# Sixteen-head attentions: loads within the first one, queries in quarters, values placed by a cyclic identity, second batch's rows in token steps

**Trace summary.** The page is one execution under the profiler, slowest core; times in us unless marked ns, Lnnn a source line. Parts: engine busy times, 40 slices in busy tenths (PEclk is TensorE's granted clock), DMA queues, the critical chain, the costliest instruction groups (busy, mean ns, idle before and its releaser), DMA issues. The chain is left out here.

```text
span 1071.8 us, 17910 instructions
## 1 busy us (share of the span) xinstructions
PE 972.5 (91%) x6268; PEld 824.5 (77%) x6269; DVE 610.7 (57%) x1272; ACT 486.9 (45%) x731; POOL 275.5 (26%) x260
## 2 busy tenths in 40 slices
PE   5899989989999999877788979979998999999996
PEld 3687878868888888555567768858786699999996
DVE  5685859971122222678798799858585622222221
ACT  2544432111111111678676587364453465656661
POOL 3000010032444442261005211210000244444442
PEclk8899999999999999988999799989999899999999
DMA  5600022014666754002000010027013422233332
GB/s 143 194 23 21 21 63 97 20 46 146 200 178 187 211 161 83 25 1 79 1 1 2 1 40 1 1 55 293 20 60 101 141 44 45 48 49 49 49 46 28
DMA packets 67814, 79.67 MB, mean 74 GB/s; under 512 B 12656, under 2 KB 52171, under 8 KB 67755
## 3 DMA queue, kind: packets, MB, share of 16 engines
q1 hardware_dynamic: 54123, 60.27, 17.1%
q0 software_dynamic: 13632, 18.62, 10.4%
HBM read 60.73 MB, written 17.83 MB: 73 GB/s over the span
## 5 line engine op out<-in xcount | busy, mean ns | idle before, releaser
L2981 PEld LDWEIGHTS ps<-room,xn_sb 128*128 128x128 f32 x1248 | 145.6, 192 | 2.7 <-issue 0.8
L2981 PE MATMUL ps<-room,xn_sb 128*128 128x128 f32 x1248 | 146.3, 275 | 0.6 <-issue 0.6
L269 POOL TENSOR_TENSOR norm_vec<-norm_vec,powers 128x4 f32<-128x4 f32 (+3 forms) x27 | 28.7, 1064 | 370.0 <-DVE norm_vec L263 369.1
L3050 ACT ACTIVATE xn_sb<-w_L_ffn_w 128x1024 f32 x78 | 82.2, 1058 | 21.2 <-DVE f_te L3147 11.2
L2934 POOL DMA_INDIRECT out_x<-f_yo,f_give x39 | 62.0, 1589 | 111.3 <-DVE f_yo L3179 93.9
L3173 DVE TENSOR_TENSOR room<-room,ps 128x512 f32<-128x512 f32 x39 | 26.8, 687 | 109.5 <-PE ps L2981 109.5
L2287 PE MATMUL ps<-b_room,room 128*128 128x256 f32 x384 | 85.6, 380 | 3.7 <-DVE room L2677 1.6
L2677 DVE TENSOR_TENSOR room<-room,ps 128x1024 f32<-128x1024 f32 x24 | 29.3, 1220 | 104.0 <-issue 78.1
L2287 PEld LDWEIGHTS ps<-b_room,room 128*128 128x128 f32 x384 | 72.6, 190 | 14.1 <-issue 1.8
L2493 ACT ACTIVATE room<-ps 128x1024 f32<-128x1024 f32 x24 | 24.6, 1025 | 115.9 <-PE ps L2267 115.9
L2244 POOL DMA_INDIRECT acc_rows<-f_eo,f_idx x32 | 52.4, 1637 | 94.6 <-DVE f_eo L2703 51.3
(11 more groups left out here) (388 smaller groups left out, 2057.5 us busy)
## 6 DMA issues: line engine op xcount, KB each, us to landing
w_L_ffn_w<-in_L_ffn_w SPq DMA_DIRECT2D x24, 512.0 KB, 8.9
b_room<-in_L_ffn_Wg SPq DMA_DIRECT2D x16, 512.0 KB
b_room<-in_L_ffn_Wu SPq DMA_DIRECT2D x16, 512.0 KB
b_room<-in_L_ffn_Wd SPq DMA_DIRECT2D x16, 512.0 KB, 6.2
xn_rows<-xn_sb SPq DMA_DIRECT2D x8, 512.0 KB, 2.9
x_sb<-in_x SPq DMA_DIRECT2D x4, 512.0 KB, 6.4
xn_sb<-in_L_ffn_w SPq DMA_DIRECT2D x2, 1024.0 KB, 8.6
x_sb<-acc_rows SPq DMA_DIRECT2D x4, 512.0 KB, 5.7
```

The source lines that it names most:

```text
L2981: m = pe.matmul(ps[:, banks[p], f * P:(f + 1) * P], wb[p][:, n, i, f * P:(f + 1) * P], xsT[p][:, i * P:(i + 1) * P], start=(i == 0), stop= ...
L3050: act.activation(wb[p][:, n, :, :], w[:, e, :, :], ACT.Copy).then_inc(w_sb, 1)
```

**Old kernel.**

| what | value |
| --- | --- |
| median of 3 runs (lowest to highest) | 1072.26 us (1070.95 to 1076.65) |
| the profiled execution's own time | 1073.49 us |
| its span in the trace | 1071.8 us |
| PE busy over the span | 972.5 us (91%) |
| DVE / ACT / POOL busy | 610.7 / 486.9 / 275.5 us |
| mean granted PE clock, share of full | 0.96 |
| first attention: first value multiplication | 46.39 us from the start |
| last attention: begin, first and end of the value multiplications | 692.7, 720.5, 814.8 us |
| ACT's copy of two turned tiles out of PSUM (L517) | 592 ns |
| PE granted clock from 40 to 45 us | 0.50 |

**Task.**

```python
def sixteen_heads(xn, ctx, mask=None):        # layers 0 and 3; ctx is 2 x 77 x 256, H = 16, HD = 16
    qh = heads(xn @ Wq.T + bq)                # xn = layernorm(x)
    kh, vh = heads(ctx @ Wk.T + bk), heads(ctx @ Wv.T + bv)
    attn = softmax(where(mask == 0, -inf, qh @ kh.T * HD ** -0.5))
    return (attn @ vh).reshape(2, 1024, 256) @ Wo.T + bo
# layer 0 has biases and the mask, layer 3 has neither
x = x + tanh(g_xattn[i]) * attention_i(layernorm(x), ctx)
x = x + tanh(g_ffn[i]) * ffn_i(layernorm(x))
```

**Change tried.** The first block of the program is gone: its loads, constants and turning of the context are done within the first attention's block (class `Opening`), with the mask and the output weights loaded ahead of the third and fourth quarter of x. `vblk` is filled on PE: for each of its ten parts one multiplication with a cyclic identity (`K.again`) brings the values to their partitions in PSUM, and DVE multiplies them with the ownership pattern into `vblk`. The first batch's queries are projected in quarters of 256 tokens, the first scores right after the first quarter. The second batch's rows are normalised on ACT and turned in token steps 1 to 4. For the last attention the first batch's rows are normalised on POOL during the ternary layer (`EarlyRows`). ACT's row loop for tiles 8 to 15 is spread over token steps 0 to 3.

```diff
--- before.py
+++ after.py
+class Opening:
...
+    def sync(self, sp):
+        K, ins = self.K, self.ins
+        sp.dma_start(K.ctx_nat[:, :, :], ins["ctx_1024"].rearrange("b k d -> k b d")).then_inc(self.ctx_in, 16)
+        sp.dma_start(K.gate[:, :, :], ins["gates"].partition_broadcast(P)).then_inc(self.gate_in, 16)
+        self.quarter(sp, 0)
+        for loads, sem in (self.first, self.second, self.third):
+            for dst, src in loads:
+                sp.dma_start(dst, src).then_inc(sem, 16)
+        self.quarter(sp, 1)
+        dst, src, sem = self.mask_load
+        sp.dma_start(dst, src).then_inc(sem, 16)
+        for dst, src in self.rest[0]:
+            sp.dma_start(dst, src).then_inc(self.rest[1], 16)
+        for q in range(2, 4):
+            self.quarter(sp, q)
...
+        pool.tensor_copy(K.again[:, :, :], K.ident[0:L, 0:L].unsqueeze(1).broadcast_to([L, 3, L])).then_inc(self.again, 1)
+        pool.wait_ge(const, 10 + 2 * CHUNKS)
...
+    def tensor(self, pe):
+        K = self.K
+        pe.wait_ge(self.const, 8)
+        pe.wait_ge(self.ctx_in, 16)
+        for b in range(B):
+            for k in range(KT):
+                m = pe.transpose(K.ps[:, 0, (k * B + b) * L:(k * B + b + 1) * L],
+                                 K.ctx_nat[:, b, k * P:(k + 1) * P], K.ident[0:L, 0:L])
+        m.then_inc(self.tr, 1)
+        pe.wait_ge(self.turned, 1)
+
...
+        for t in range(lo, hi):
+            pool.tensor_scalar(K.xn[:, t, :], K.x[:, t, :], nv[:, 3, t:t + 1], nv[:, 7, t:t + 1], ALU.subtract,
+                               ALU.mult).then_inc(done, 1)
+
     def on_dve(self, dve, lo, hi):
...
+class EarlyRows:
...
+    def __init__(self, nc, ctx, K):
+        self.norm = Rows(nc, ctx, K, "early_rows_", [(0, TB), (TB, NT)])
+        self.stat, self.rows = semaphores(nc, ctx, "early_rows_", "stat rows")
+
+    def first_moments(self, dve):
+        dve.wait_ge(self.stat, TB)
+        self.norm.moments(dve, 0)
+
+    def first_rows(self, pool):
+        self.norm.root(pool, 0)
+        pool.wait_ge(self.norm.s_pow, 1)
+        self.norm.on_pool(pool, 0, TB, self.rows)
...
+    HALF = NC // 2
+    SECOND = {1: 4, 2: 5, 3: 6, 4: 7}
...
             def _(sp):
-                def place_values():
-                    sp.wait_ge(s_vblk, 2)
-                    sp.wait_ge(s_vn, 1)
-                    for h, part, lo, hi in pieces:
-                        sp.dma_start(vblk[lo - part * P:hi - part * P, :, part, h - head0[part], 0:HD],
-                                     vnat[lo - h * L:hi - h * L, :, h * HD:(h + 1) * HD]).then_inc(s_put, 16)
-
-                if mask is not None:
-                    sp.dma_start(mi[:, :, :], mask.rearrange("(t p) k -> p t k", p=P)).then_inc(s_mask, 16)
-                place_values()
+                if first:
+                    opening.mask_load = (mi[:, :, :], mask.rearrange("(t p) k -> p t k", p=P), s_mask)
+                    opening.sync(sp)
                 for dst, src, sem in prefetch:
...
+                def first_queries(u):
+                    pe.wait_ge(s_turned, u + 1)
+                    for ct in range(KT):
+                        for k in range(KT):
+                            m = pe.matmul(ps[:, QB[u], ct * 256:(ct + 1) * 256], wq[:, k, ct * P:(ct + 1) * P],
+                                          K.xnT[:, k, 2 * u * P:(2 * u + 2) * P], start=(k == 0), stop=(k == KT - 1))
+                        m.then_inc(q_ps, 1)
+
+                def place_values():
+
+                    pe.wait_ge(s_vn, 1)
+                    pe.wait_ge(s_turned, 2)
+                    again = K.again[:, :, :].rearrange("l h k -> l (h k)")
+                    for part in range(NC):
+                        w, h = rows[part], head0[part]
+                        m = pe.matmul(ps[0:w, 6 + part // HALF, part % HALF * 96:(part % HALF + 1) * 96].rearrange("p (b c) -> p b c", b=B),
+                                      again[:, part * P % L:part * P % L + w], vnat[:, :, h * HD:(h + 3) * HD], start=True, stop=True)
+                        if part % HALF == HALF - 1:
+                            m.then_inc(s_vp, 1)
+
+                def turn_second(n):
+
+                    u = SECOND[n]
+                    pe.wait_ge(norm.by_act, ahead_rows + 2 * u - 6)
+                    pe.wait_ge(s_used, n + 3)
+                    for t in (2 * u, 2 * u + 1):
+                        for k in range(KT):
+                            m = pe.transpose(ps[:, 2 * k + t % 2, 0:P], K.xn[:, t, k * P:(k + 1) * P], K.ident[:, :])
+                    m.then_inc(s_tr, 1)
+
                 def queries(b, half, banks):
-                    pe.wait_ge(s_turned, 4 * b + 2 * half + 2)
...
+                if first:
+                    opening.tensor(pe)
+                    pe.wait_ge(*k_in)
+                    keys_of_context()
+                    pe.wait_ge(*v_in)
+                    values_of_context()
+                    turn_rows(0)
+                    turn_rows(1)
+                    pe.wait_ge(*q_in)
+                    pe.wait_ge(s_kt, KT)
+                    first_queries(0)
+                    pe.wait_ge(opening.identb, 1)
+                else:
+                    pe.wait_ge(*k_in)
+                    keys_of_context()
+                    turn_rows(0)
+                    turn_rows(1)
+                    values_of_context()
+                    pe.wait_ge(s_kt, KT)
+                    first_queries(0)
+                pe.wait_ge(s_kblk, KBLK)
+                scores(0)
                 pe.wait_ge(s_vn, 1)
-                turn_rows(0)
-                turn_rows(1)
-                pe.wait_ge(*q_in)
-                queries(0, 0, (0, 1))
+                first_queries(1)
+                if first:
+                    pe.wait_ge(opening.again, 1)
+                place_values()
                 turn_rows(2)
                 turn_rows(3)
-                pe.wait_ge(s_kblk, KBLK)
-                scores(0)
-                pe.wait_ge(s_kt, KT)
-                queries(0, 1, (4, 5))
                 scores(1)
-                for u in range(4, 8):
-                    turn_rows(u)
-                pe.wait_ge(*rest_in)
-                pe.wait_ge(s_turned, 8)
...
                 for n in range(NT):
                     if ahead is not None:
                         ahead.tensor_ready(pe, n)
+                    if n - 1 in SECOND:
+                        pe.wait_ge(s_turned, SECOND[n - 1] + 1)
                     if n == TB - 2:
                         pe.wait_ge(s_used, n + 2)
                         queries(1, 0, (0, 1))
                         queries(1, 1, (2, 3))
-                    elif n + 2 < NT:
+                    elif 0 < n < NT - 2:
                         scores(n + 2)
-                    if n == 0 and bo is not None:
-                        pe.wait_ge(s_gbo, 1)
+                    if n == 0:
+                        pe.wait_ge(q_sb, 4 * KT)
                     turn(n, (0, 1))
                     if n:
                         turn_heads(n - 1)
                     else:
-                        pe.wait_ge(s_put, 16 * len(pieces))
-                        pe.wait_ge(s_vn, 1)
+                        scores(2)
+                        pe.wait_ge(s_vblk, 3)
+                        if bo is not None:
+                            pe.wait_ge(*rest_in)
+                            pe.wait_ge(s_bvb, 1)
+                            for k in range(KT):
+                                m = pe.matmul(ps[:, 7, D:2 * D], bvb[:, k, :], wo[:, k, :], start=(k == 0), stop=(k == KT - 1))
+                            m.then_inc(s_bo, 1)
                     turn(n, (2,))
                     if n == TB - 2:
                         pe.wait_ge(s_kblk, KBLK + KT)
                         pe.wait_ge(q_sb, 8)
                         scores(n + 2)
                     values(n)
+                    if n in SECOND:
+                        turn_second(n)
                     if ahead is not None:
                         ahead.tensor(pe, n, s_used)
...
+                if first:
+                    opening.scalar(act)
+                    act.wait_ge(*k_in)
+                    copy_keys()
+                    copy_values()
+                    copy_rows(0)
+                    copy_rows(1)
                     act.wait_ge(*q_in)
-                copy_queries(0, 0, (0, 1))
+                    copy_first_queries(0)
+                    act.wait_ge(norm.s_shift, 1)
+                    norm.on_act(act, 4, 6)
+                    norm.on_act(act, 6, TB)
+                else:
+                    copy_keys()
+                    copy_rows(0)
+                    copy_rows(1)
+                    copy_first_queries(0)
+                    copy_values()
+                copy_first_queries(1)
+                exps(0)
                 copy_rows(2)
                 copy_rows(3)
-                act.wait_ge(norm.s_shift, 1)
-                norm.on_act(act, TB, TB + 4)
```

(162 more changed lines are left out.)

159 lines of the change are left out of this document (107 added, 52 removed).

**Outcome.** Faster: a run takes 1.4% less time than it did.

| | before | after |
| --- | --- | --- |
| median, in runs made side by side | 1071.88 us | 1056.68 us (1055.57 to 1058.06) |
| ratio, with its 95% interval | | 0.9857 (0.9830 to 0.9884) |
| span of the profiled execution | 1071.8 us | 1056.3 us |
| PE busy | 972.5 us (91%) | 968.4 us (92%) |
| mean granted PE clock | 0.96 | 0.968 |

The account below looks back on a forecast made before the run. PE was taken to set the pace in both token loops, with slack only in the openings. The terms 6.5 - 5.5 + 7.5 - 4.5 gave 4 us, plus a lean of some 3 us: 1065 us, range 1055 to 1073.

Parts of the forecast that it names:

- PE paces the loops, the openings have the slack: Both attentions: PE sets the pace once the token loop runs, and only their openings have slack.
- The first attention's opening: Start to first values of the first attention: first values near 40 instead of 46.4 us, 6.5 us gained.
- The first scores: First attention: one quarter of the queries, no later groups' moments and an earlier mask bring them about 7 us earlier.
- The forecast's 2 us for the border: First attention's opening: without the block border the keys start as soon as their weights land, some 2 us earlier.
- The lost clock: First attention's opening: PE's lost clock may shrink too, a lean to some 3 us more gain.
- The turns in the steps: Second batch's turns cost about 4.5 us per attention; statistics and moments add about 1 us of DVE in the first.
- The placement on PE: Before the first values: ten multiplications of 96 columns cost PE about 3 us, bounded from below by 2.33 us.
- The placement, "not on PE's path by itself": Value placement by 50 DMAs: this DMA work is not on PE's path by itself; no size given.
- The last attention's opening: Last attention: rows already normalised, no long wait or low clock; first values after 20.3 instead of 27.8 us, 7.5 gained.
- The slower way: Steps 0 to 4: loaded DVE falls behind, PE waits, gains are lost, near 1079 us; slower by over 0.5% 0.09.
- its clock part: Within the slower way, steps 0 to 4: PE waits for DVE and its clock falls again; no separate size.

**Why the prediction was right in direction and too small in size.**

The prediction said 1065 us, with a range of 1055 to 1073; measured were 1056.7 us against 1071.9 before. The direction held and the time lies at the low end of the range, but the gain is 15.2 us and not 7. The main cause of the gain is that PE waits less in the openings of the two attentions, and no longer works there at half speed. The first values of the first attention come 13.2 us earlier and those of the last 8.4 us earlier after its start, together 21.7 us. Of these, 12.6 us are time in which PE was idle, and 9.1 us are busy time, though the work is nearly the same (eight tiles' turns per attention, about 2 us, moved out, and 2.3 us of placement came in): the mean granted clock of the two openings was 0.85 and 0.88 before and is 1.00 in both. The token steps give back 6.8 us.

- **PE paces the loops, the openings have the slack.** Right. The loops did not get shorter, the openings did.
- **The first attention's opening, forecast as 6.5 us.** This is the term that failed: it measured 13.2. Two parts of it. The first scores were forecast 7 us earlier and came 10.7 earlier (17.79 instead of 28.53). In the kernel before two chains led to them. DVE started behind the block border, its statistics at 10.3 us, and worked through all sixteen tiles before it made the mask, ready at 28.5. PE was done with its own work at 26.8, after 5.85 us for the first half of the queries, mostly at half speed, against 3.60 us for the same work at full clock; the forecast had no term for this. In the changed kernel the mask is ready 12.3 us earlier and PE's own chain is 9.0 us shorter. The forecast's 2 us for the border are borne out: the keys start 2.1 us earlier, and with the border put back alone the first scores came 2.4 us later. How the rest divides between DVE's shorter queue and PE's is not shown, as neither was changed alone. From the first scores to the first values the forecast had about as much time as before, and it became 2.5 us less (15.4 instead of 17.9), though placement was added: the second batch's turned rows and their wait of 2.17 us are out of this stretch, and the clock stayed at 1.00 where it had been at 0.50 from 40 to 45 us.
- **The lost clock, forecast as "some 3 us more".** Named, but as a lean at the end of the sum and not as a price on each wait. With the second batch's rows turned ahead of the loop again, PE waited 5.5 us, ran at 0.50 behind it, and the kernel took 1078.5 us, 21.8 more than the changed one. With PE kept busy in those waits by transposes that nobody reads it took 1069.8. So about 8.7 of 21.8 us went with the clock. The Trainium skill says of the clock, in "TensorE: Matmul & The Clock Gate" (The HAM clock gate): "the default state is throttled, and activity releases the throttle." The trace agrees for the window from 40 to 45 us, at 1.00 with the waits filled and at 0.50 without. The window before it read 0.73 with PE busy for 4.26 of 5 us.
- **The turns in the steps, forecast as 4.5 us per attention and 1 us more on DVE in the first.** This term was too large in the first attention: 2.1 measured instead of 5.5. Each of steps 1 to 4 became only 0.4 us longer there, the turns themselves taking 0.62 us on PE, so hardly anything waited for the copies or for DVE's added statistics. For the last attention the size was right (4.7 measured). What the forecast missed is the other side. It booked the deferral as a cost, while the opening without it would have waited for DVE's and ACT's rows; undone alone, it costs 21.8 us.
- **The placement on PE, forecast as about 3 us.** It measured 2.31, as long as ten value multiplications with 51 columns (2.33), though it has 96: the forecast had scaled it up by its columns.
- **The placement, "not on PE's path by itself".** Right for the kernel before: with the placement moved to PE alone that kernel took 1080.9 us instead of 1072.7, with nothing gained. Wrong for the changed kernel: with the small DMAs put back alone it took 1081.0 us, since the 25 issues take 21 us in a row and PE then waits 5.9 and 10.9 us for them. A wait that is hidden before becomes the longest one once the others are taken away.
- **The last attention's opening, forecast as 7.5 us.** Nearly right (8.4). The forecast did not see that POOL's eight rows, 12.6 us, would hold back the root that DVE waits for at the end of the ternary layer, so that the block started 1.0 us later after PE's last work. With the rows normalised inside the attention again the kernel took 1061.0 us, so they are worth it.
- **The slower way, a kernel near 1079 us.** It did not come: DVE kept pace in steps 0 to 4. Of its clock part there was a little: in the last attention a stretch of steps 2 and 3 runs below full clock, and step 2 takes 7.6 us where step 3 takes 6.4.

What stays open: the single undone parts cost 24.3, 21.8, 6.4 and 4.4 us and their sum is far above 15.2, since the first two guard the same opening. How the gain divides among them is therefore not a sum that could be given. The 1.8 us gained behind the last attention and about 4 of the 6.4 us that the block border costs were not traced to a cause. Why the clock fell at the start of the last attention in all five traces with one part undone, and not in the changed kernel's own, is open too; it is worth some 1.6 us. The arrangement of queries in quarters, and DVE's order of statistics and mask, were not tried by themselves.

**What to carry to other kernels.**

Price every wait of PE in an opening twice: once for its length, and once for the work behind it at half the clock. Where turning the rows ahead cost 21.8 us here, about 8.7 went with the clock and 13 with the waits. When several producers feed one start, look for the longest chain of each (DMA issues, DVE's queue, ACT's rows) and not only for the one that ends last now: taking the DMAs away alone gained nothing here (1080.9 us against 1072.7), the whole change gained 15.2. Work whose inputs are late belongs behind the start, even when each piece then costs a little more.

**What the runs showed of the hardware.**

- 25 small DMAs between two SBUF tiles, 3 to 10 KB for the most, kept SP's queue for 21.2 to 21.4 us, 0.81 us each in the median. The 16 DMA engines were busy for 8% of the time meanwhile, so this rate and not the bytes set when the last landed.
- The clock fell during waits of 5.9, 5.5 and 10.9 us. Behind those of 5.9 and 10.9 us ten fp32 value multiplications took 4.35 instead of 2.33 us. A long wait is not needed: with the second batch's rows turned ahead in the last attention, waits of 1.3 and 1.8 us came with 0.50 from 720 to 730 us. The clock also read 0.83 from 710 to 720 us in the changed kernel, where PE was busy for 9.17 of 10 us and no wait shown was over 0.9 us; before and around the low stretch nothing longer is to be seen.
- POOL took 1.22 us in the median (up to 2.41) to normalise a tile of 128x256 fp32 with two scalars per partition, DVE 0.41. The Trainium skill, "GPSIMD Engine Reference" (Engine selection), calls an elementwise operation with one input "roughly line-rate" on this engine; here, beside a busy DVE, it took three times DVE's time, and the measurement decides.
